# The next batch's first-norm statistics taken under the output projection, its Q, K, V products spread over steps 9 to 60

**Profiler page.** One profiled execution on the slowest core, in us unless ns is written; L12 is line 12 of the kernel. 1 busy time (PEld: TensorE's weight loads), 2 busy tenths in 40 slices (PEclk: granted clock), 3 DMA queues, 4 the chain that ended last, 5 costly groups with the idle time before them and its releaser, 6 DMA issues.

```text
span 7158.7 us, 136172 instructions
## 1 busy us (share of the span) xinstructions
PE 6334.7 (88%) x43360; PEld 4004.7 (56%) x43360; DVE 5937.4 (83%) x7137; ACT 4693.5 (66%) x6673; POOL 3146.6 (44%) x1533
## 2 busy tenths in 40 slices
PE   6998799987999879989799888998799987999878
PEld 2664457644575546745467445764457544575544
DVE  0778989799896998969988799878989799896995
ACT  2665678666685667846777467766678566685664
POOL 0105771067601874018730388105771077601873
PEclk9999899998999989999799998999899998999979
DMA  3425783367923777238762487425783367823776
GB/s 142 150 91 160 178 201 118 115 160 167 238 67 135 166 173 204 72 137 189 179 169 87 137 202 186 136 96 154 178 203 115 120 158 168 233 66 136 168 174 174
DMA packets 432957, 1092.13 MB, mean 153 GB/s; under 512 B 50056, under 2 KB 50184, under 8 KB 428000
## 3 DMA queue, kind: packets, MB, share of 16 engines
q1 hardware_dynamic: 256672, 671.49, 28.5%
q0 software_dynamic: 157120, 378.04, 27.3%
q10 hardware_dynamic: 18432, 33.56, 1.3%
HBM read 564.39 MB, written 250.10 MB: 114 GB/s over the span
## 4 chain that ended last, share of the span: by engine, by line
PE 64%; issue 14%; DVE 8%; POOL 5%; ACT 5%; DMA 3%; SPq 1%; DVEq 1%; ACTq 0%; POOLq 0%
PE ps L1238 39%; PE ps L1483 11%; PE ps L1347 7%; POOL area_s L695 4%; PE ps L1288 3%; ACT area_h L830 2%; DVE area_h L1161 2%; DMA z_keep<-z_st 2%; DVE area_s L1053 2%; PE ps L1290 1%; ACT area_s L821 1%; DVE area_dt L1149 1%; PE ps L1432 1%; DMA area_acc<-area_w 1%; ACT k_stack L798 1%
## 5 line engine op out<-in xcount | busy, mean ns | idle before, releaser
L695 POOL TENSOR_TENSOR area_s<-area_u,area_s 128x1024 f32<-128x1024 f32 x1024 | 2536.6, 2546 | 666.3 <-DVE area_u L1152 387.0
L1161 DVE TENSOR_TENSOR_SCAN area_h<-ps,area_s 128x1024 f32<-128x1024 f32 x1024 | 2333.3, 2279 | 28.4 <-POOL area_s L695 15.0
L1483 PEld LDWEIGHTS ps<-ident,area_h 128*128 128x128 f32 x8192 | 1008.7, 151 | 961.0 <-DVE area_acc L1171 484.9
L1483 PE MATMUL ps<-ident,area_h 128*128 128x128 f32 x8192 | 1201.6, 294 | 382.1 <-DVE area_h L1161 205.7
L821 ACT ACTIVATE area_s<-area_s,negmax 128x1024 f32<-128x1024 f32 x1024 | 1177.6, 1150 | 406.6 <-DVE negmax L1053 406.1
L1053 DVE CUSTOM_DVE_ANT_0 area_s<-ps,area_dt 128x1024 f32<-128x1024 f32 x1024 | 1242.5, 1214 | 106.7 <-PE ps L1238 104.8
L888 ACT ACTIVATE ps<-area_dt,negA 128x1024 f32<-128x1024 f32 x1024 | 1145.9, 1120 | 240.3 <-DVE area_h L1161 120.9
L682 POOL TENSOR_TENSOR area_s<-area_s 128x1024 f32<-128x1024 f32 x64 | 176.1, 2752 | 2495.9 <-ACT area_s L861 2495.9
L874 ACT ACTIVATE area_w<-ps,C_nat 128x512 f32<-128x512 f32 x1024 | 703.8, 687 | 824.7 <-PE ps L1483 811.6
L1347 PE MATMUL ps<-ident,area_s 128*128 128x128 f32 x8192 | 1131.7, 277 | 35.9 <-ACT area_s L821 18.7
L1347 PEld LDWEIGHTS ps<-ident,area_s 128*128 128x128 f32 x8192 | 941.0, 142 | 267.6 <-ACT area_h L830 74.1
(11 more groups left out here) (125 smaller groups left out, 5560.2 us busy)
## 6 DMA issues: line engine op xcount, KB each, us to landing
area_acc<-area_w POOLq DMA_DIRECT2D x256, 1024.0 KB, 8.7
area_s<-b_rows SPq DMA_DIRECT2D x256, 512.0 KB, 5.0
q_stack<-qk_keep SPq DMA_DIRECT2D x520, 128.0 KB, 2.7
k_stack<-qk_keep SPq DMA_DIRECT2D x520, 128.0 KB, 3.2
qk_keep<-q_stack SPq DMA_DIRECT2D x144, 256.0 KB, 5.0
qk_keep<-k_stack SPq DMA_DIRECT2D x144, 256.0 KB, 5.3
area_s<-z_keep SPq DMA_DIRECT2D x72, 512.0 KB, 4.5
y_keep<-area_acc POOLq DMA_DIRECT2D x8, 4096.0 KB, 14.6
```

What stands on the lines that cost most here:

```text
L695: pool.tensor_tensor(dbu[:, dl % 2, :], U[:, k // (NS * DL) * DL + dl, :], bb[:, q, :], ALU.mult).then_inc(s_dbu.sem, 1)
L1161: v.tensor_tensor_scan(out=hs[:, q, dl, :], data0=banks(2 * (dl % 2)), data1=dbu[:, dl % 2, :], initial=0.0, op0=ALU.mult, op1=ALU.add).th ...
L1483: last = nc.tensor.transpose(ps[:, 4 + n % 2, dl * P:(dl + 1) * P], hs[:, r % 2, dl, n * P:(n + 1) * P], ident[:, :])
```

**Timings so far.**

| quantity | value |
|---|---|
| median of 3 runs | 7165.17 us (7164.62 to 7170.4) |
| profiled execution | 7160.22 us, span 7158.7 us |
| TensorE busy | 6334.7 us (88%) |
| VectorE busy | 5937.4 us (83%) |
| ScalarE busy | 4693.5 us (66%) |
| GpSimd busy | 3146.6 us (44%) |
| mean granted TensorE clock | 0.934 of full speed |

**Task.**

```python
xn = layer_norm(x, norm_w, norm_b)                       # the "first norm"
q, k, v = xn @ q_w + q_b, xn @ k_w + k_b, (xn @ v_w + v_b) * mask
y = softmax(q k^T + (1 - mask) * -1e6) v                 # 16 heads of 32
x1 = x + silu(layer_norm(y) * (1 + scale) + shift) @ out_w + out_b
xz = (layernorm(x1) * g + b, then * (1 + s) + t) @ in_proj_w.T
u = silu(conv4(x_in)); dt, B, C = projections of u
h = h * exp(dt * A) + (dt * u) * B ; y = sum over 16 states of h * C   # scan over 1024 steps
out = x1 + gate * ((y + u * D_param) * silu(z)) @ out_proj_w.T
```

**Patch.** A second copy of the next batch's x is loaded during attention into the free half of the accumulator. The row statistics of the next batch's first norm are taken from it between the tiles of the output projection, and its root and shift follow beside those of the second norm, each norm with its own small tiles. The normalising in the scan's second half starts at step 4, its transposes at step 5, the products at step 9 and end at step 59. The broadcast of out_b moves to another area.

```diff
-N0_STEP, QKV_STEP = 13, 17
+N0_STEP, QKV_STEP, QKV_SPAN = 5, 9, 51
-STATS_AT, INV_AT, ROOT_AT, SHIFT_AT, NORM_AT = 5, 8, 10, 10, 12
+NORM_AT = 4
+NEXT_STATS = ((0, 1), (2, 3), (4, 5), (6,), (), (7,), (), ())
 def product_step(m):
-    return QKV_STEP + m * 47 // 96
+    return QKV_STEP + m * QKV_SPAN // 96
...
+        X_next = area_acc[:, NT * D:2 * NT * D].rearrange("p (n d) -> p n d", n=NT)
-        ob_bc = area_acc[:, 4 * T:4 * T + D]
+        ob_bc = area_w1[:, D + 2 * P:2 * D + 2 * P]
...
+                after = (inst + 1) & (B - 1)
+                pool.dma_start(X_next, x[columns(after, 1), :, :].rearrange("a (n p) d -> p (a n) d", p=P)
+                               ).then_inc(s_xrow.sem, 16)
...
             def normalise_next(inst, n):
+                if n == 0:
+                    act.wait_ge(*s_xn.at(inst, 16))
...
-                root(n2, b)
+                root(n2, b, 0)
+                for hf in range(2):
+                    root(n0, b + 1, hf)
+                root(n2, b, 1)
...
-                            if dg and r * DL + dl == ROOT_AT:
-                                root(n0, b + 1)
...
                     if n == HALF:
                         normalise(n2, b, X, 0)
+                    if n == 0:
+                        dve.wait_ge(*s_xrow.at(b, 16))
+                    for i in NEXT_STATS[n]:
+                        row_stats(n0, X_next, i)
+                    if n == NT - 2:
+                        for hf in range(2):
+                            inverse_var(n0, b + 1, hf)
                 inverse_var(n2, b, 1)
                 normalise(n2, b, X, 1)
+                for hf in range(2):
+                    shift_next(b + 1, hf)
...
                             scan(r, q, dl)
                             add(r - 1, 2 * dl)
-                            if dg:
-                                at = r * DL + dl
-                                if STATS_AT <= at < STATS_AT + HALF:
-                                    if at == STATS_AT:
-                                        dve.wait_ge(*s_xn.at(b + 1, 16))
-                                    row_stats(n0, XN, 2 * (at - STATS_AT))
-                                    row_stats(n0, XN, 2 * (at - STATS_AT) + 1)
-                                if at == INV_AT:
-                                    inverse_var(n0, b + 1, 0)
-                                    inverse_var(n0, b + 1, 1)
-                                if at == SHIFT_AT:
-                                    shift_next(b + 1, 0)
-                                    shift_next(b + 1, 1)
```

More of the change, by code:

```diff
@@ L266, in build @@
         gain1, shift1 = sb("gain1", [P, B * KD]), sb("shift1", [P, B * KD])
[L267 to L271, removed]
         negmax = sb("negmax", [P, TILES])
@@ L345, in build, with __init__ @@
         class Norm:
-            def __init__(self, n):
+            def __init__(self, n, rows=None):
+                self.rows = rows or (sb(f"{n}_st", [P, NT, 6]), sb(f"{n}_mv", [P, NT, 2]), sb(f"{n}_rv", [P, NT]),
+                                     sb(f"{n}_rs", [P, NT]), sb(f"{n}_nm", [P, NT]))
                 self.stats = sig(f"{n}_stats", NT)
@@ L357, in __init__ @@
                 self.ready = sig(f"{n}_ready", 2 * KD)
-        n0, n1, n2 = Norm("norm0"), Norm("norm1"), Norm("norm2")
+        n0, n1 = Norm("norm0"), Norm("norm1")
+        n2 = Norm("norm2", n1.rows)
+        s_xrow = sig("next_x_for_rows_loaded", 16)
         s_madd = sig("mask_bias_ready", 1)
@@ L751, in _, with root @@
             nc.scalar.activation(negA[:, :], col("alog", 0, ND * NS), ACT.Exp).then_inc(s_ea.sem, 1)
[L753 to L758, removed]
+            def root(N, b, hf):
+                _, _, rv, rstd, _ = N.rows
+                rows = slice(hf * HALF, (hf + 1) * HALF)
+                act.wait_ge(*N.inv.at(b, hf + 1))
+                act.nop(nofuse=True)
+                nc.scalar.activation(rstd[:, rows], rv[:, rows], ACT.Sqrt).then_inc(N.rstd.sem, 1)
             def affine(N, b, gains, shifts, func):
@@ L771, in normalise_next @@
                 act.nop(nofuse=True)
+                if n == 0:
+                    act.wait_ge(*s_xn.at(inst, 16))
+                    act.nop(nofuse=True)
+                _, _, _, rstd, nmr = n0.rows
                 nc.scalar.activation(XN[:, n, :], XN[:, n, :], ACT.Identity, scale=rstd[:, n:n + 1], bias=nmr[:, n:n + 1]
@@ L806, in _ @@
             act.wait_ge(s_pro.sem, PRO)
-            root(n0, 0)
+            for hf in range(2):
+                root(n0, 0, hf)
             for n in range(NT):
@@ L832, in _ @@
                                              ACT.Copy).then_inc(s_pa.sem, 1)
-                root(n1, b)
+                for hf in range(2):
+                    root(n1, b, hf)
                 act.wait_ge(*s_wgs.at(b, 16))
@@ L1001, in row_stats @@
             def row_stats(N, src, n):
-                v.bn_stats(stats[:, n, :], src[:, n, :]).then_inc(N.stats.sem, 1)
+                v.bn_stats(N.rows[0][:, n, :], src[:, n, :]).then_inc(N.stats.sem, 1)
             def inverse_var(N, b, hf):
+                stats, mv, rv, _, _ = N.rows
                 rows = slice(hf * HALF, (hf + 1) * HALF)
@@ L1016, in normalise @@
             def normalise(N, b, src, hf):
+                _, mv, _, rstd, nmr = N.rows
                 rows = slice(hf * HALF, (hf + 1) * HALF)
@@ L1027, in shift_next @@
             def shift_next(inst, hf):
+                _, mv, _, rstd, nmr = n0.rows
                 rows = slice(hf * HALF, (hf + 1) * HALF)
```

**Outcome.** The kernel now needs 1.6% less time.

The changed kernel takes 7054.5 us (7050.59 to 7057.1, 4 runs), beside 7164.9 us before in the same session: a ratio of 0.9844, 95% interval 0.9827 to 0.9861. That is 110 us less, 13.8 us per batch; 7040 us (7010 to 7085) had been predicted.

The account below looks back on a forecast made before the run. VectorE was taken to bound the second scan half's first steps, TensorE the products and last four steps. Per batch 8.7 + 7.5 - 0.5 = 15.7 us, times 8 about 126 us saved: 7040 us, range 7010 to 7085.

Parts of the forecast that it names:

- The statistics leave the scan: Scan's second half, first steps, where VectorE sets the pace: moving the row statistics out saves 8.7 us per batch.
- The output projection absorbs them: Attention's output projection, paced by TensorE: the statistics fit VectorE's 2.02 us idle per tile; 0.5 us per batch charged.
- Spreading them gives little in the middle ... I count nothing. The end matters: Scan's second half: spreading products earns nothing mid-scan; the last four steps, left with only transposes, save 7.5 us per batch.
- The rival, products crawling at the half clock: Scan's second half: half-clock products stall the scan, 18 us per batch lost against 15.7 won, 7185 us; slower 0.03.

**Why the prediction was right in total and wrong on the schedule.**

The main cause: the next batch's row statistics no longer hold up VectorE in the scan's second half, where it sets the pace, and the products start earlier, where TensorE has idle time and VectorE does not wait for it. With the statistics alone moved, the kernel took 7109.05 us against 7166.52; with the new schedule on top, 7054.5.

- **The statistics leave the scan, 8.7 us per batch: held.** With only this part moved the scans of the second half became 7.8 us per batch shorter. Up to the half's 33rd scan the gain was the full 8.7 us; 0.9 us of it was lost again in the later steps.
- **The output projection absorbs them for 0.5 us: mis-sized.** Between the last masked maximum and the first convolution 1.4 us per batch were added. The tiles themselves keep TensorE's pace (VectorE's idle time per tile fell from 2.02 to 0.83 us, and to 0.21 us ahead of the last). About 1.2 us lie ahead of them (the mean time from the last masked maximum to the first tile's addition rose from 23.9 to 25.1 us) and 0.2 us behind. Of the 1.2, 0.8 us is the norm of the attention output, whose last normalising ends 17.8 us after that maximum instead of 17.05, in each of the 8 batches. The other 0.4 us is TensorE's, between this norm and the first tile: it needs 5.9 us where the granted clock is 1.00 and 8.3 us where it is 0.65, and both kernels show batches of several clocks. In the norm the change also puts a no-op between ScalarE's wait and its square root (a line left out of the diff above), and the table load has moved behind the wait. ScalarE's timeline before:

```profile
1342.20 1.28 ACT L758 ACT_TABLE_LOAD   x1
1345.28 0.20 ACT L758 ACTIVATE rstd<-rv 128x4 f32<-128x4 f32 x1 [1.79 <-DVE rv L1014]
```

And after the change:

```profile
1332.38 1.28 ACT L762 ACT_TABLE_LOAD   x1 [3.14 <-DVE norm_rv L1025]
1333.68 0.20 ACT L762 ACTIVATE norm_rs<-norm_rv 128x4 f32<-128x4 f32 x1
```

Before, the 1.28 us load passed while ScalarE waited for the variance; after, it follows that wait. That the no-op moved it is read from the traces and was not tried by itself.
- **"Spreading them gives little in the middle ... I count nothing. The end matters", 7.5 us for the emptied last four steps: this is the step that failed.** The tail did shrink, by 5.5 us per batch (12.7 to 7.2), and its steps took 1.5 us instead of the 2 that had been estimated. The 15.6 us that the 7.5 were worked out from also reach 2.5 us past VectorE's last addition (it ends at 1918.53, the stretch at 1921.00), into a pause that no emptied step shortens. But emptying the tail is not what earns. With products packed into steps 17 to 59, again without products in the last four steps but with no early start, the kernel took 7154.29 us, 45 us more than with the statistics alone: the scans grew by 8.8 us per batch, and in their last 46.2 us TensorE was busy without a break. With products from step 9 to 63, an early start and a filled tail, it took 7040.78 us, 14 us less than the change. What earns is that the products begin 43.1 us after the half's first scan instead of 65.8 (74.5 before the change). This stretch of 22.7 us, first with the statistics alone moved, then in the changed kernel (us, then PE, PEld, DVE, ACT, POOL, granted clock, DMA share, GB/s):

```profile
1741.70:1764.40 22.70, 17.35 (x97) 14.19 (x95) 21.59 (x15) 20.93 (x29) 20.73 (x10) 0.72 0.65 136
```

```profile
1734.90:1757.60 22.70, 22.64 (x101) 13.22 (x101) 22.68 (x17) 18.34 (x24) 20.52 (x10) 1.00 0.82 197
```

TensorE fills up and VectorE still does not wait: the 21st scan starts 61.1 us after the first with the early products and 61.0 without. The gain comes in the later steps, which have fewer products: in one batch's half VectorE's additions wait 7.5 us for TensorE with the statistics alone, 2.0 in the changed kernel, 0.3 with steps 9 to 63 and 16.6 with steps 17 to 59. That was worth 3.1 us per batch in the changed kernel and 4.8 us with steps 9 to 63; "I count nothing" should have been this term. The earlier norm transposes also end the half clock sooner, 35 us after the first scan instead of 56, and eight of the scan's transposes take 1.04 us instead of 1.97 from then on. So part of the room in the early steps comes from the clock; no run parts the two.
- **The missed cost: the turn of the loop.** The empty tail lets the last product's copy come early, and with it a 2 MB load. It, and a 256 KB load of the gate behind it, now run while the engines go back to the loop's start. The pause from the last addition to attention's first maximum rose from 3.4 to 8.7 us, of which a readier ScalarE gives part back; pause and attention together lost 14.9 us over the run. With both loads held back until attention's fourth score tile the pause was 5.5 us and the kernel took 7033.6 us. That the instructions of the loop's start stand in line behind the load is the reading that fits, and it is not shown directly: ScalarE's table load, which waits for no semaphore, was 5.53 us late, and the instruction packets moved only late in the pause, in a stretch in which the load took 99.2% of the 16 DMA engines. The packets' own time in the queue is not shown. The rest of the pause, 5.5 against 3.4 us, was not tried; an accumulating 1 MB transfer is in flight there, and the first four score matmuls take 2.07 us after TensorE's idle time, where they took 1.20 us before the change. The Trainium skill ("Runtime: NRT & Kernel Launch", section on instruction fetch mechanics) says that a taken branch whose target isn't held on the engine forces a DMA fetch before execution goes on; the traces agree with it in that packets of the instruction queues move in each of these pauses. VectorE's pause is 2.3 us with nearly idle DMA engines and 6.6 us with full ones; TensorE's reaches 8.5 us with full ones.
- **The rival, products crawling at the half clock: did not happen.** The granted clock was 0.50 in the first 29 us of the scan half. The first norm's transposes start at 1722.21, 30 us after the first scan; from 1726.84 on the scan's eight transposes take 1.04 us instead of 1.97, and the first product starts at 1734.93. So the clock rose ahead of the products, as the prediction expected.

Two errors partly offset each other, which was luck: 7.5 us were booked for the tail, against 5.5 measured less 1.9 for pause and attention, and nothing for the middle, against 3.1. By the stretches of the timeline, 7.8 + 3.1 + 5.5 - 1.9 - 1.4 = 13.1 us per batch, which is the 104.5 us between the two profiled spans; the medians differ by 110 us, 13.8 per batch, and 15.7 had been forecast.

**What to carry to other kernels.**

Move work to where the pacing engine of a stage is another one, and look for its idle time first: a product taken from a full stretch earns only if it lands in an idle one, and an emptied tail alone can cost time. When the last work of a loop body gets shorter, look at which transfers it releases: a large load issued just before the loop's turn can hold up the whole kernel, and one wait on the next pass's first results moves it out of the way. After adding a no-op between a wait and a function that needs another table, check in the trace that the table load still stands ahead of the wait; here it no longer did.

**What the runs showed of the hardware.**

- At the loop's start stands a pause that no semaphore explains, read at one turn of each kernel. On VectorE it was 2.3 us with nearly idle DMA engines, 6.6 us with the 2 MB load in flight and 3.4 us with that load held back. On ScalarE it was 5.5 us with the load issued before the pause, 3.5 us with it issued 0.1 us into the pause and 2.3 us with it held back. TensorE showed none before the change, when its own work ended last, 8.5 us after it and 4.8 us with the load held back.
- The four bare steps of the tail, eight 128x128 transposes each with VectorE and ScalarE emptying their two banks in turn, repeat every 1.5 us at the full clock; the transposes are 1.09 us of it.
